# Rail matrices, edge counting and the attention's linear layer in one block, with x loaded by tiles and 125-row transfers cut into 112 and 13 rows

**Profile.** One profiled execution on the slowest core, in us unless ns is written; L12 is line 12 of the kernel. 1 busy time (PEld: TensorE's weight loads), 2 busy tenths in 40 slices (PEclk: granted clock), 3 DMA queues, 4 the chain that ended last, 5 costly groups with the idle time before them and its releaser, 6 DMA issues. The chain is left out here.

```text
span 3052.8 us, 35285 instructions
## 1 busy us (share of the span) xinstructions
PE 2807.3 (92%) x13066; PEld 1852.4 (61%) x13066; DVE 1620.0 (53%) x2626; ACT 806.0 (26%) x940; POOL 111.6 (4%) x128
## 2 busy tenths in 40 slices
PE   3999559959999999999999999999999699979898
PEld 2555348836666666666666666666666465665666
DVE  4666678775555555555555555555555642213111
ACT  2111256533222232222323222232222221010111
POOL 0000000000000000000000000000000000000122
PEclk7999879959999999999999999999999799989999
DMA  5100100021101111110111101111010201023896
GB/s 155 32 27 29 63 26 1 1 95 40 61 33 65 35 39 61 34 66 34 40 60 39 61 33 60 40 39 61 33 39 1 74 1 25 5 98 125 305 349 204
DMA packets 110058, 197.78 MB, mean 65 GB/s; under 512 B 24218, under 2 KB 71452, under 8 KB 109987
## 3 DMA queue, kind: packets, MB, share of 16 engines
q1 hardware_dynamic: 101343, 176.35, 17.5%
q0 software_dynamic: 7344, 15.37, 1.4%
q10 hardware_dynamic: 1300, 5.12, 0.4%
HBM read 166.35 MB, written 27.40 MB: 63 GB/s over the span
## 5 line engine op out<-in xcount | busy, mean ns | idle before, releaser
L1017 PE MATMUL rails_ps_acc<-rails_w_hi,rails_hid_hi 128*125 128x512 f16 x2560 | 971.6, 380 | 8.1 <-DVE rails_hid_lo L939 8.1
L1017 PE MATMUL rails_ps_acc<-rails_w_lo,rails_hid_hi 128*125 128x512 f16 x2560 | 971.5, 379 | 0.0
L1017 PE MATMUL rails_ps_acc<-rails_w_hi,rails_hid_lo 128*125 128x512 f16 x2560 | 971.3, 379 | 0.0
L974 DVE SCALAR_TENSOR_TENSOR keep_X<-rails_ps_acc,rails_out_scale,keep_X 125x512 f32<-125x512 f32 x640 | 479.6, 749 | 708.1 <-PE rails_ps_acc L1017 708.1
L862 ACT ACTIVATE rails_act_f<-rails_ps_h,keep_scale_gelu 128x1000 f32<-128x1000 f32 x160 | 175.1, 1094 | 1198.1 <-PE rails_ps_h L1003 1198.1
L1017 PEld LDWEIGHTS rails_ps_acc<-rails_w_hi,rails_hid_lo 128*125 128x125 f16 x2560 | 349.9, 137 | 203.7 <-issue 1.0
L1017 PEld LDWEIGHTS rails_ps_acc<-rails_w_hi,rails_hid_hi 128*125 128x125 f16 x2560 | 349.9, 137 | 200.9 <-issue 9.5
L1017 PEld LDWEIGHTS rails_ps_acc<-rails_w_lo,rails_hid_hi 128*125 128x125 f16 x2560 | 349.9, 137 | 191.0 <-issue 0.8
L939 DVE SCALAR_TENSOR_TENSOR rails_hid_lo<-rails_act_f,keep_scale_hidden,rails_hid_hi 128x1000 f16<-128x1000 f32 x160 | 200.5, 1253 | 52.5 <-ACT rails_hid_hi L870 52.5
L870 ACT ACTIVATE rails_hid_hi<-rails_act_f,keep_scale_hidden 128x1000 f16<-128x1000 f32 x160 | 180.5, 1128 | 31.1 <-ACT rails_act_f L862 29.7
L754 PE MATMUL att_ps_o<-att_zh,counts_cnt 125*125 125x257 f32 x800 | 175.6, 383 | 6.2 <-DVE counts_cnt L679 6.2
(11 more groups left out here) (272 smaller groups left out, 2488.9 us busy)
## 6 DMA issues: line engine op xcount, KB each, us to landing
rails_w_land<-cproj SPq DMA_DIRECT2D x32, 2048.0 KB, 7.7
ffn_w<-W SPq DMA_DIRECT2D x51, 1024.0 KB, 8.8
keep_X<-x SPq DMA_DIRECT2D x1, 5000.0 KB
z_d<-count_z SPq DMA_DIRECT2D x10, 500.0 KB
att_zh<-z_d SPq DMA_DIRECT2D x4, 1250.0 KB
rails_xs<-rails_xt_hi SPq DMA_DIRECT2D x64, 78.1 KB
rails_xs<-rails_xt_lo SPq DMA_DIRECT2D x64, 78.1 KB
xn_d<-ffn_xn SPq DMA_DIRECT2D x10, 500.0 KB
```

Of the source, the lines that this page charges most:

```text
L974: nc.vector.scalar_tensor_tensor(to, ps_acc[0:P, j, :], out_scale[b][0:P, 0:1], to, ALU.mult, ALU.add).then_inc(acc_used, 1)
L1017: mm = nc.tensor.matmul(ps_acc[0:P, j, :], hid[k2][l][:, k, (j // 2) * P:(j // 2 + 1) * P], w[b][r][:, k, cols], start=(k == 0 and n == 0) ...
```

**Starting point.**

| | us |
|---|---|
| median of 3 runs | 3053.31 (3052.76 to 3058.8) |
| profiled execution, its own time | 3054.53 |
| span of its profile | 3052.8 |
| PE busy | 2807.3 (92%) |
| DVE busy | 1620.0 (53%) |
| ACT busy | 806.0 (26%) |
| POOL busy | 111.6 (4%) |
| mean DMA rate over the span | 63 to 65 GB/s |

**Computes.**

```python
x = x + gnn0(layernorm(x), W, a_l, a_r, src, dst)     # graph attention, 4 heads of 256
x = x + rails(layernorm(x), maker, up, cproj)         # 64 rails of 16, gelu, 16384 -> 1024
x = x + gnn1(layernorm(x), edge_index, W, b)          # degree-normalised graph convolution
x = x + experts(layernorm(x), w1s, w2s, w3s, W1, W2, W3, Wg)   # shared and 1 of 8 experts

def gnn0(h, W, a_l, a_r, src, dst):
    z = einsum('ni,hif->nhf', h, W)
    el, er = einsum('nhf,hf->nh', z, a_l), einsum('nhf,hf->nh', z, a_r)
    e = leaky_relu(el[src] + er[dst], 0.2)
    alpha = exp(e - max_by_dst(e)[dst]); alpha /= sum_by_dst(alpha)[dst]
    return sum_by_dst(alpha * z[src])
```

**Patch.**

`prepare` and `count_and_z` become one function, `opening`, with one block. x is loaded tile by tile, two tiles ahead of the weights W, four behind them, and the last four once the combined rail blocks, which now lie in their place in `X`, have been split. Arrays of the rail part lie in the room of the count arrays. The product of the rail weights (`combine`) runs on TensorE after the first tile's counting, its peaks, scales and split on VectorE and ScalarE during tiles 0 to 2. One of the two spreads of the rail weights (`mk`) goes from VectorE to ScalarE. The statistics of the layer norm go in three parts (tiles 0 to 1, 2 to 5, 6 to 9) in place of two. `rows_to` cuts transfers of 125 rows into 112 and 13: the loads of x, the stores of the counts and of z, the attention's loads of z, and the experts' stores `xn_d` and `xs_d`.

```diff
+WIDE = 112
+def rows_to(queue, to, source, done):
+    queue.dma_start(to[0:WIDE], source[0:WIDE]).then_inc(done, 16)
+    queue.dma_start(to[WIDE:P], source[WIDE:P]).then_inc(done, 16)
...
+        comb = X_all[:, LATE:TILES, :]...        # LATE = 6
...
 # SyncE
-                sp.dma_start(X[:], x.rearrange("(t p) d -> p t d", p=P)).then_inc(x_in, 16)
+                x_load(0)
+                x_load(1)
+                for k in range(KT):
+                    sp.dma_start(wz[:, k, :], w[k * 128:(k + 1) * 128, :]).then_inc(wz_in[k], 16)
+                for n, row in enumerate((a_l, a_r)):
+                    sp.dma_start(rows[:, n, :], row.partition_broadcast(128)).then_inc(rows_in, 16)
+                for t in range(2, LATE):
+                    x_load(t)
+                for t in range(TILES):
+                    sp.wait_ge(u_ready, t + 1)
+                    rows_to(sp, counts[t * P:(t + 1) * P, :], cnt[:, t, :], u_stored)
+                    if t == 2:
+                        sp.wait_ge(lo_set, 1)
+                        for n in range(LATE, TILES):
+                            x_load(n)
+                    sp.wait_ge(z_set, 2 * t + 2)
+                    rows_to(sp, z_d[t * P:(t + 1) * P, :], z[:], z_stored)
...
 # VectorE
-                dve.wait_ge(x_in, 16)
-                stats(0, 1)
-                spread(0, 1, 1)
+                stats(0, 0, 2)
+                spread(0, 0, 2)
                 normalise(0)
+                dve.wait_ge(bounds_out, 1)
                 for t in range(TILES):
...
-                    if t == 0:
-                        stats(1, TILES)
-                        spread(1, TILES, 2)
+                    hots(t)
+                    if t == 1:
+                        spread(1, 2, LATE)
+                    if t == 4:
+                        spread(2, LATE, TILES)
                     if t + 1 < TILES:
                         normalise(t + 1)
+                    if t == 0:
+                        comb_peaks()
+                        stats(1, 2, LATE)
+                    if t == 1:
+                        comb_scales()
+                    if t == 2:
+                        comb_lo()
+                    if t == 3:
+                        stats(2, LATE, TILES)
...
 # TensorE
+                def combine():
+                    pe.wait_ge(spread_set, 2)
+                    for o in range(OCTETS):
+                        if o >= 3:
+                            pe.wait_ge(comb_set, o - 2)
+                        for h in range(HEADS):
+                            mm = nc.tensor.matmul(ps_t[:, o % 3, h * 128:(h + 1) * 128], ...)
+                        mm.then_inc(comb_sum, 1)
...
                     mm.then_inc(counted, 1)
                     pe.wait_ge(xt_set, t + 1)
+                    if t == 0:
+                        combine()
                     half_z(t, 0)
                     pe.wait_ge(f_ready, t + 1)
+                    if t == 0:
+                        pe.wait_ge(comb_set, OCTETS)
...
 # ScalarE
-                root(0, 1, 2)
+                for b in range(2):
+                    up_of = nc.scalar.activation(upb[:, :, b, :], ...)
+                up_of.then_inc(spread_set, 1)
+                root(0, 0, 2)
+                for r in range(8):
+                    mk_of = nc.scalar.activation(mk[:, :, r, :], ...)
+                mk_of.then_inc(spread_set, 1)
                 x_copy(0)
...
 # experts, ScalarE's queue
-                    act.dma_start(xs_d[t * P:(t + 1) * P, :], X[:, t, :]).then_inc(xs_stored[t], 16)
+                    rows_to(act, xs_d[t * P:(t + 1) * P, :], X[:, t, :], xs_stored[t])
```

More of the change, by code:

```diff
@@ L72, in recycle @@
     nc.all_engine_barrier()
[L75 to L100, removed]
@@ L263, with opening @@
 SPLIT = (("hi", "hi"), ("hi", "lo"), ("lo", "hi"))
-def count_and_z(nc, edges, ident, counts, ct, cnt, deg, X, x_in, w, a_l, a_r, z_d, el, er):
-    with ExitStack() as ctx:
-        c = Core(nc, ctx, "count")
+def rows_to(queue, to, source, done):
+    queue.dma_start(to[0:WIDE], source[0:WIDE]).then_inc(done, 16)
+    queue.dma_start(to[WIDE:P], source[WIDE:P]).then_inc(done, 16)
+def opening(nc, ident, room, counts, ct, cnt, deg, X_all, x, w, a_l, a_r, z_d, el, er, src, dst, maker, up, combs, scales):
+    OCTETS = RAILS // 8
+    LATE = 6
+    X = X_all[0:P]
+    with ExitStack() as ctx:
+        c = Core(nc, ctx, "open")
+        src_f, dst_f = c.sb("src_f", [P, 2 * CHUNKS], F32), c.sb("dst_f", [P, 2 * CHUNKS], F32)
+        src_i, dst_i = c.sb("src_i", [P, CHUNKS], I32), c.sb("dst_i", [P, CHUNKS], I32)
+        ends, ends_all = c.sb("ends", [P, 2 * GROUPS], F32), c.sb("ends_all", [P, 2 * GROUPS], F32)
+        least_of = c.sb("least_of", [P, GROUPS], F32)
+        iota_i = c.sb("iota_i", [P, NODES], I32)
+        zeros_h = c.sb("zeros_h", [P, P], F16)
         iota_h = c.sb("iota_h", [P, NODES], F16)
@@ L272, in count_and_z @@
         hot_dst = [c.sb(f"hot_dst{k}", [P, P], F16) for k in range(GROUP)]
+        small_i = c.sb("small_i", [1, 3 * TILES * GROUPS + TILES * TILES], I32)
+        tile_start_i, group_up_i, group_down_i = [small_i[:, k * TILES * GROUPS:(k + 1) * TILES * GROUPS]
+                                                  .rearrange("p (t g) -> p t g", t=TILES) for k in range(3)]
+        before_i = small_i[:, 3 * TILES * GROUPS:].rearrange("p (t u) -> p t u", t=TILES)
         tile_start, group_up = c.sb("tile_start", [1, TILES, GROUPS], F32), c.sb("group_up", [1, TILES, GROUPS], F32)
         group_down, before = c.sb("group_down", [1, TILES, GROUPS], F32), c.sb("before", [1, TILES, TILES], F32)
-        reach_hi = c.sb("reach_hi", [1, TILES, GROUPS], F32)
-        reach_lo = c.sb("reach_lo", [1, TILES, GROUPS], F32)
+        reach_hi, reach_lo = c.sb("reach_hi", [1, TILES, GROUPS], F32), c.sb("reach_lo", [1, TILES, GROUPS], F32)
         meets = c.sb("meets", [1, TILES, GROUPS], F32)
@@ L279, in count_and_z @@
         last, width = c.sb("last", [1, TILES], F32), c.sb("width", [1, TILES], F32)
-        earlier = c.sb("earlier", [1, TILES, TILES], F32)
-        offset = c.sb("offset", [1, TILES], F32)
+        earlier, offset = c.sb("earlier", [1, TILES, TILES], F32), c.sb("offset", [1, TILES], F32)
         bounds = c.sb("bounds", [1, 3, TILES], I32)
         wz = c.sb("wz", [128, KT, DIM], F32)
-        rows = c.sb("rows", [P, 2, DIM], F32)
+        rows = c.sb("rows", [128, 2, DIM], F32)
         stat = c.sb("stat", [P, TILES, 2, 6], F32)
@@ L291, in count_and_z @@
         deg_part = c.sb("deg_part", [P, TILES, TILES], F32)
+        own, own_low = c.sb("own", [128, 8, RAIL_W], F32), c.sb("own_low", [128, 8, RAIL_W], F32)
+        side = c.sb("side", [128, 2], F32)
+        peaks, tops = c.sb("peaks", [128, OCTETS], F32), c.sb("tops", [128, OCTETS + 1], F32)
+        peak, two, up_scale = c.sb("peak", [128, 1], F32), c.sb("two", [128, 1], I32), c.sb("up_scale", [128, 1], I32)
+        hid_scale = c.sb("hid_scale", [128, 1], I32)
+        lent = room[:, 0:2 * (4096 + 4096 + 512 + 2048)].bitcast(F32)
+        mk = lent[:, 0:4096].rearrange("p (a r i) -> p a r i", r=8, i=RAIL_W)
+        upb = lent[:, 4096:8192].rearrange("p (a b k) -> p a b k", b=2, k=RAIL_UP)
+        mk_c = lent[:, 8192:8704].rearrange("p (o f) -> p o f", o=OCTETS)
+        up_c = lent[:, 8704:10752].rearrange("p (o f) -> p o f", o=OCTETS)
+        comb = X_all[:, LATE:TILES, :].rearrange("p t d -> p (t d)").rearrange("p (o f) -> p o f", o=OCTETS)
+        count_f = iota_i[:].bitcast(F32)
         ps_count = c.ps("ps_count", [P, 3 * BANK])
@@ L294, in count_and_z @@
         ps_z = c.ps("ps_z", [P, 2, BANK])
+        iotas, own_set, side_set, ident_zero, ident_set = [c.sem(n) for n in ("iotas", "own_set", "side_set", "ident_zero", "ident_set")]
+        edges_in, weights_in, rows_in = c.sem("edges_in"), c.sem("weights_in"), c.sem("rows_in")
+        x_in, wz_in = [c.sem(f"x_in{t}") for t in range(TILES)], [c.sem(f"wz_in{k}") for k in range(KT)]
+        floats, ends_mine, ends_out = c.sem("floats"), c.sem("ends_mine"), c.sem("ends_out")
         step, bounds_out = c.sem("bound_step"), c.sem("bounds_out")
+        spread_set, comb_sum, comb_set, peaks_set, tops_set = [c.sem(n) for n in ("spread_set", "comb_sum", "comb_set", "peaks_set", "tops_set")]
+        scale_step, hi_set, lo_set = c.sem("scale_step"), c.sem("hi_set"), c.sem("lo_set")
         hot_ready, hot_used = c.sem("hot_ready"), c.sem("hot_used")
@@ L298, in count_and_z @@
         turned, tu_ready, u_stored = c.sem("turned"), c.sem("tu_ready"), c.sem("u_stored")
-        wz_in, rows_in = [c.sem(f"wz_in{k}") for k in range(KT)], c.sem("rows_in")
         stat_set, std_set, rstd_set, xn_set = c.sem("stat_set"), c.sem("std_set"), c.sem("rstd_set"), c.sem("xn_set")
@@ new lines, in _ @@
+                pool.wait_ge(own_set, 1)
+                nc.gpsimd.affine_select(out=own_low[:], in_=own_low[:], compare_op=ALU.is_ge, fill=0.0, base=0,
```

(115 more changed lines are left out.)

194 lines of the change are left out of this document (43 added, 151 removed).

**Predicted.** The load of x was taken to bound the opening, TensorE the loop, and stores to xs_d the experts' chain. 3053.3 - 33 (opening) - 10 (experts) = 3010 us, range 2995 to 3027.

**Effect.**

| | before | after |
|---|---|---|
| median, us | 3054.82 (3052.76 to 3058.8, 4 runs) | 3008.28 (3004.85 to 3008.82, 4 runs) |
| span of the profile, us | 3052.8 | 3006.2 |
| PE busy, us | 2807.3 | 2802.5 |
| DVE busy, us | 1620.0 | 1614.2 |

The account below looks back on a forecast made before the run.

Parts of the forecast that it names:

- What held the opening: Opening: load of x, issued at 2.68 us, holds VectorE's statistics until 59.08 and the loop until 64.23; net gain 33 us.
- The loop's start near 21 us: Opening: two tiles' statistics (1.29 us each) and about 2.5 us more start the loop near 21 us, 43 us earlier.
- the bounds of the edge groups would fit into VectorE's wait for x: Opening: the bounds of the groups, short work on VectorE, fit into the wait for two tiles of x.
- The landing: Opening: 1000 KB of x behind rail weights landed by 9.58 us take at most 11 us more, estimated 6.
- 2.5 us for root and normalising: Opening, before the loop: root and normalising after two tiles' statistics take about 2.5 us.
- What the loop gives back: Loop: rail weights' product in tile 0 costs about 10 us with its waits; VectorE's added work a microsecond or two.
- The earlier end of the block: End of the opening's block: the last store of z lands sooner, worth 2 us.
- The experts: Experts: the chain's 22.77 us on stores to xs_d become about 11; some lost in gathers behind, leaving 10 us gained.
- wider transfers would double the stores' rate: Experts: the rate of the stores to xs_d was taken to double with wider transfers.
- The weights' prefetch: Experts: prefetch on the same DMA engines (0.66 busy) keeps the stores from gaining more.
- The way to slower: Loop: VectorE becomes the limit, added work and smaller transfers hold each tile by 5 us: 3062 us; slower has 0.04.

**Why the prediction was right, and where a step of it missed.**

The prediction was 3010 us, 33 us from the opening and 10 from the experts; measured were 3008.28 us, and in the trace 32.4 and 13.9. The total is nearer than its terms: the loop started 5.8 us later than forecast, it gave back some 4 us less, and the experts gained 3.9 us more. That the two errors of the opening nearly cancel is luck.

**What held the opening: right as to x, but x was not all of it.** The prediction said that the loop over tiles waited for all of x (issued at 2.68 us, used at 59.08) and would now wait for two tiles of ten. The first one-hot matrix of the loop went from 64.23 to 26.84 us, and this earlier start is the main cause of the result. But x was only the last thing to arrive. VectorE itself was busy with the rail weights and then with the bounds of the edge groups (which groups belong to which tile) until 41.21 us:

```profile
29.31 4.49 DVE L214 SCALAR_TENSOR_TENSOR early_comb_lo<-prepare_comb,prepare_up_scale,early_comb_hi 128x4096 f16<-128x4096 f32 x1 [3.40 <-ACT early_comb_hi L153]
...
41.06 0.15 DVE L376 TENSOR_SCALAR count_bounds<-count_offset 1x10 int32<-1x10 f32 x1
```

With the old order and x alone loaded in 112 and 13 rows, x ended no wait any more, and still the loop started at 47.85 us and the kernel took 3038.27 us. So the wait for x was worth 16.4 of the 37.4 us. The other 21.0 us came from the new order, which takes the work on the rail weights off the way to the loop: the bounds now end at 20.94 us. The prediction named x alone as what held the loop; that cost its forecast of the start nothing, as it added up the new opening from its own parts. With the new order and the transfers of the opening and of the attention whole, the loop started at 27.84 us and the kernel took 3015.55 us, so with only two tiles to land, wider loads bring the start forward by 1 us more. What waiting for two tiles in place of ten is worth within the new order was not run by itself.

**The loop's start near 21 us: missed by 5.8 us.** The failed step is that the bounds of the edge groups would fit into VectorE's wait for x. The landing was well judged, 6 us behind weights seen at 9.58 us: with the statistics moved ahead, they started on the second tile at 15.39 us. But the bounds need a reduction on GpSimd that starts only at 14.97 us, though GpSimd was free from 5.7 us and its input was set at 6.9. So bounds (15.66 to 20.94 us) and statistics with normalising (20.87 to 25.01) stand one behind the other. That is some 5 us. The rest is the way from the statistics to the loop: the prediction took 2.5 us for root and normalising, where its own rows have 3.86 (60.37 to 64.23 us) and the changed kernel took 3.5. Putting the statistics ahead of the bounds did not help: 26.38 us for the loop's start, 3006.88 us in all.

**What the loop gives back: over-sized.** The prediction took 10 us for the product of the rail weights and 1 to 2 for VectorE's added work. Measured is 7.2 us between the first and the last copy of counts, and the product took 7.32 us on TensorE, where it had taken 9.06 before. The peaks, scales, split and statistics cost nothing visible: from 40 to 300 us TensorE is busy all of 260 us, VectorE 180.3. The earlier end of the block, put at 2 us, gave 2.6; with the transfers whole, the way from the last copy of z to the attention grew by 2.8 us again.

**The experts: the mechanism right, the term under-sized.** The prediction had the 22.77 us that the chain stood on the stores to xs_d fall to 11, and some of that be lost behind. That wider transfers would double the stores' rate was assumed, with no row for it. In fact the last store had landed 7.3 us behind the last row (2787.1 to 2794.41 us), GpSimd's wait fell from 44.19 to 27.82 us, the first slot came 15.9 us sooner, and 2.0 us were lost in the slots behind. The chain of waits no longer stands on these stores, but only just: TensorE is through 0.1 us after the gathers that follow them. With these ten stores alone whole again the kernel took 3025.66 us. The weights' prefetch did not hold the stores back as much as assumed: both together ran at 392 GB/s, where 222 had been moved.

**Why 112 and 13.** While x loaded alone in 125 rows, 0.32 of the 16 DMA engines were busy, which is 5 of 16:

```profile
18.00:33.00 15.00, 5.12 (x46) 4.93 (x45) 9.30 (x15) 7.61 (x8) 0.40 (x1) 0.83 0.32 131
```

Cut into 64 and 61 rows, the experts' stores took the kernel to 3098.92 us, with GpSimd waiting 117.48 us and, for long stretches, a DMA share of 0.06 at 26 GB/s, which is one engine of 16: the count of rows decides, not the number of transfers. The Trainium skill's page DMA: Bandwidth & Descriptors, in its section on why a DMA increments its semaphore by 16, states that a transfer from these queues goes over the largest number of engines up to 16 that divides the slowest dimension of both its sides. By that rule, 125 rows use 5, 112 use 16, 13 use 13 and 61 use one; the 0.32 and the 0.06 here agree with the first and the last, and the two runs with other stores with the order of the rest.

**The way to slower** that was named, VectorE as the loop's limit with 5 us more a tile, did not come: from first to last copy of counts the nine steps took 253.9 us before and 261.1 after, and the rail product alone is 7.3 of that. Two sums of the prediction are off by little: an opening of 25 us and experts of 0 make 3028 us for the top of its range and not 3027, and ten tiles at 5 us on the 3010 make 3060 and not 3062.

**What to carry to other kernels.**

Look at the DMA share of a stretch in which one transfer runs alone: the 0.32 and the 0.06 here were transfers that did not spread, and the row count was the thing to cut differently. Widen the transfers that end a wait, let the first work wait for the first tiles instead of for the whole array, and take off the way to it what it does not need. Here the new order took the loop's start from 64.23 to 27.84 us with no load widened, widening alone took it to 47.85, and widening was worth all in the experts. When two inputs of one engine land together, its two pieces of work add up, and neither order of them helps.

**What the runs showed of the hardware that was not expected.**

GpSimd's first reduction over partitions starts 8.2 to 9.8 us after GpSimd comes to it with no releaser in the trace (9.28 us of idle time in the changed kernel, 8.19 with VectorE's statistics ahead of its bounds, 9.84 with the reduction put first on GpSimd), and an iota behind it stood another 7.46 us. In the kernel before, the wait could not be seen: the reduction's input came at 15.10 us, and it started 0.15 us behind it.

```profile
15.25 0.59 POOL L173 PARTITION_ALL_REDUCE edges_ends_all<-edges_ends  x1 [9.66 <-DVE edges_ends L195]
```

The Trainium skill's GPSIMD Engine Reference, section Instruction dispatch, tells of about 6 us for the first call of a freshly loaded kernel with no visible instruction; the wait here has that form, but is 2 to 4 us longer. That code is being loaded was not shown by itself: from 5.7 to 15 us the changed kernel's trace has no packet of a queue for instructions.

The product of the rail weights, 64 equal matmuls, took 9.06 us where TensorE had been idle for 14 us before it, and 7.32 us straight behind the counting. In the second case the median was 275 ns. In the first, the 25 in the first 4.6 us had a median of 421 ns, the longest 579, and those in the next 4.6 us took 275 each, although the granted clock stands at 1.00 (2.4 GHz) in both halves. What held them is open.
